# Later weight loads in eight parts, rope groups moved within a tile, and a second pair of PSUM banks for the own latent keys

**Profiler page.** The page is one execution under the profiler, slowest core; times in us unless marked ns, Lnnn a source line. Parts: engine busy times, 40 slices in busy tenths (PEclk is TensorE's granted clock), DMA queues, the critical chain, the costliest instruction groups (busy, mean ns, idle before and its releaser), DMA issues.

```text
span 2916.1 us, 54398 instructions; the slowest of 8 cores (2903.9 to 2916.1 us)
## 1 busy us (share of the span) xinstructions
PE 2723.6 (93%) x18672; PEld 1420.6 (49%) x18672; DVE 1399.1 (48%) x2793; ACT 1406.6 (48%) x2167; POOL 226.9 (8%) x392
## 2 busy tenths in 40 slices
PE   2799998999999999999999999999999689999999
PEld 2444444455555555555555555555555334444444
DVE  5311003555544267777777777777777610000000
ACT  5200003555556577778777778877887410000000
POOL 0000000000000001111111111111111110000000
PEclk9899999999999999999999999999999899999999
DMA  9265434665465168888778778878777986666563
GB/s 268 49 110 106 91 58 122 163 176 147 139 191 171 49 113 148 152 151 140 135 140 147 140 145 149 147 137 142 142 138 142 177 177 143 141 147 142 135 142 91
DMA packets 700969, 404.25 MB, mean 139 GB/s; under 512 B 620256, under 2 KB 640864, under 8 KB 687008
## 3 DMA queue, kind: packets, MB, share of 16 engines
q1 hardware_dynamic: 681696, 305.35, 47.1%
q0 software_dynamic: 19008, 95.43, 19.5%
HBM read 304.97 MB, written 39.85 MB: 118 GB/s over the span
## 4 chain that ended last, share of the span: by engine, by line
PE 76%; DMA 9%; ACT 8%; issue 2%; SPq 2%; ACTq 1%; DVE 1%; DVEq 0%; POOL 0%; POOLq 0%
PE ps L593 15%; PE ps L382 12%; PE ps L518 7%; PE ps L462 7%; PE ps L512 7%; PE ps L536 7%; PE ps L572 6%; DMA probsT<-probs 5%; PE ps L540 5%; PE ps L598 4%; ACT probs L942 3%; PE ps L482 3%; DMA wqrb<-wqr 2%; SPq L1131 1%; ACT xn_b L832 1%
## 5 line engine op out<-in xcount | busy, mean ns | idle before, releaser
L942 ACT ACTIVATE probs<-ps,stats 128x1024 bf16<-128x1024 f32 (+1 forms) x640 | 659.7, 1031 | 102.8 <-DVE stats L786 58.7
L593 PE MATMUL ps<-woutb,attn_cat 128*128 128x512 bf16 x2048 | 456.0, 380 | 0.1
L572 PE MATMUL ps<-vtm,probsT 128*128 128x130 bf16 x4608 | 372.2, 221 | 48.1 <-DMA probsT<-probs 47.1
L536 PE MATMUL ps<-kfm,qnp 128*128 128x512 bf16 x1152 | 357.2, 383 | 32.2 <-ACT probs L942 30.0
L572 PEld LDWEIGHTS ps<-vtm,probsT 128*128 128x128 bf16 x4608 | 303.1, 98 | 154.5 <-issue 98.3
L593 PEld LDWEIGHTS ps<-woutb,attn_cat 128*128 128x128 bf16 x2048 | 200.8, 98 | 243.4 <-issue 3.3
L382 PE MATMUL ps<-xnfmB,wbuf 128*128 128x512 bf16 (+1 forms) x1344 | 291.8, 379 | 1.3 <-DVE xnfmB L663 1.3
L817 DVE TENSOR_TENSOR outb<-ps,xdb 128x512 f32<-128x512 f32 x64 | 44.1, 691 | 513.3 <-PE ps L598 458.1
L790 DVE TENSOR_REDUCE stats<-ps 128x1 f32<-128x1024 f32 x192 | 235.1, 1224 | 99.8 <-PE ps L540 95.7
L518 PE MATMUL ps<-wuvb,ckvfm 128*128 128x256 bf16 x2048 | 266.9, 274 | 0.0
L512 PE MATMUL ps<-ckvfm,wukb 128*128 128x512 bf16 x1024 | 264.1, 381 | 0.4
(11 more groups left out here) (117 smaller groups left out, 2654.7 us busy)
## 6 DMA issues: line engine op xcount, KB each, us to landing
xbuf_b<-xkv SPq DMA_DIRECT2D x48, 1024.0 KB, 7.3
woutb<-wout POOLq DMA_DIRECT2D x15, 2048.0 KB, 15.5
xbuf_a<-xkv SPq DMA_DIRECT2D x16, 1024.0 KB, 16.3
xdb<-xkv SPq DMA_DIRECT2D x64, 256.0 KB, 6.4
out_own<-outb SPq DMA_DIRECT2D x64, 256.0 KB, 4.3
wbuf<-wqd POOLq DMA_DIRECT2D x12, 1024.0 KB, 10.0
wqnb<-wqn POOLq DMA_DIRECT2D x32, 384.0 KB, 6.6
probsT<-probs SPq DMA_TRANSPOSE x640, 3.0
```

The lines of the kernel that those rows point to most:

```text
L536: e.matmul(pair(par)[:, j * 512:(j + 1) * 512], qnp[p % 2][:, (h % 2) * 1024 + qt * 128:(h % 2) * 1024 + (qt + 1) * 128], kfm[p % 2][h % 2 ...
L572: m = e.matmul(bank(4 + i % 2)[:, 0:130], probsT[i % NPT][:, k * 128:(k + 1) * 128], v4[h // 2 % 2][:, 8 * g + k, h % 2, :], start=(k == 0 ...
L593: e.matmul(bank(tt), attn3[:, fc, tt * 128:(tt + 1) * 128], w3[:, k, :], start=(half == 0 and k == 0), stop=False)
L942: e.activation(probs[i % NPR][:, 0:wid], pair(i % 2)[:, 0:wid], ACT.Exp, bias=nm[i % 8], scale=-1.0 if qt in blocks(qt, g) else 1.0).then_ ...
```

**Timings so far.**

| | before |
|---|---|
| time, median of 3 runs | 2921.38 us (2919.99 to 2923.78) |
| profiled execution, its own time | 2917.6 us |
| its span, slowest core (core 0) | 2916.1 us |
| spans of the other cores | 2903.9 to 2914.7 us |
| granted TensorE clock, mean of each core | 0.979 to 0.989 |
| TensorE busy | 2723.6 us, 93% |
| ScalarE busy | 1406.6 us, 48% |
| VectorE busy | 1399.1 us, 48% |
| GpSimd busy | 226.9 us, 8% |
| TensorE's share of the chain that ended last | 76% |
| DMA's and ScalarE's shares of it | 9% and 8% |

**Computes.**

```python
xn = _layernorm(x)                                  # (2, 4096, 4096)
c_q = xn @ w_q_down                                 # 1536
q_nope = (c_q @ w_q_up_nope)                        # 32 heads x 128
q_rope = rope(c_q @ w_q_up_rope)                    # 32 heads x 64
c_kv = xn @ w_kv_down                               # 512, shared by the heads
k_rope = rope(xn @ w_k_rope)                        # 64, shared by the heads
q_lat = einsum('bhsd,hdr->bhsr', q_nope, wuk)
scores = (q_lat . c_kv + q_rope . k_rope) / sqrt(192), causal
out = softmax(scores) @ c_kv, then @ wuv per head, then @ w_out
ffn = sum over 64 experts k of G[:, k] * (xn @ A[k].T) @ B[k], G = softmax of the top 16 router scores
x + out + 2 * ffn
```

**Change tried.** Three things change. A pair's weights of keys and values are loaded in eight parts of 256 columns, each with a DMA of its own, at ticks 14, 17, ... 35 of a pair, where two DMAs at tick 4 loaded them whole (TensorE still waits for all of them in tick 0 of the next pair). The rope groups move from the even fills 2 to 32 to the odd fills 5 to 35, so each is the first fill of a tile, and its transposes R stand between the two halves of that tile's KV instead of behind the next fill. The latent keys of the own tiles 1, 3, 5 and 7 go to banks 0 and 1 instead of 4 and 5, and their products wait for the tile two back instead of the one before.

```diff
@@ class Front
-        self.ropes = list(range(2, 34, 2))
+        self.ropes = list(range(5, 37, 2))
@@
             s += [("T", n, 3), ("KV", n, 0)]
+            if i < 16:
+                s.append(("R", 5 + 2 * i, 0))
             s.append(("KV", n, 1))
@@
     def fill(self):
         self.steps.append(("F", self.nf, 0))
-        if self.nf - 1 in self.ropes:
-            self.steps.append(("R", self.nf - 1, 0))
         self.nf += 1
@@
+        def kv_bank(n):
+
+            return 0 if n < 8 and n % 2 == 1 else 4
@@ def pe_front
-                    if n > 0 and q == 0:
-                        e.wait_ge(s_ck, n)
-                        e.wait_ge(v_kr, n)
+                    kb = kv_bank(n)
+                    if n == 1 and q == 0:
+                        e.wait_ge(ev_p[0], (U_F - 1) // 2 + 1)
+                    if n > 1 and q == 0:
+                        e.wait_ge(s_ck, n if n >= 8 else n - 1)
+                        e.wait_ge(v_kr, n if n >= 8 else n - 1)
@@
-                        e.matmul(bank(4)[:, 0:512], lhs, wkv3[:, dc, 0:512], start=(dc == 0), stop=(dc == 31))
-                        m = e.matmul(bank(5)[:, 0:64], lhs, wkv3[:, dc, 512:576], start=(dc == 0), stop=(dc == 31))
+                        e.matmul(bank(kb)[:, 0:512], lhs, wkv3[:, dc, 0:512], start=(dc == 0), stop=(dc == 31))
+                        m = e.matmul(bank(kb + 1)[:, 0:64], lhs, wkv3[:, dc, 512:576], start=(dc == 0), stop=(dc == 31))
@@ def pe_attention
-            e.wait_ge(ld_wk[0], 32)
+            e.wait_ge(ld_wk[0], 128)
@@
                     if tick % plan.per == 0:
-                        e.wait_ge(ld_wk[a % 2], 32 * (a // 2 + 1))
+                        e.wait_ge(ld_wk[a % 2], 128 * (a // 2 + 1))
@@ def dve_key_rope
-            kr, ct, sn = bank(5)[:, 0:64], ktab[n % 2][:, 0:64], ktab[n % 2][:, 64:128]
+            kr, ct, sn = bank(kv_bank(n) + 1)[:, 0:64], ktab[n % 2][:, 0:64], ktab[n % 2][:, 64:128]
@@ def act_front
-                    e.copy(ckvtm[n % 2][:], bank(4)).then_inc(s_ck, 1)
+                    e.copy(ckvtm[n % 2][:], bank(kv_bank(n))).then_inc(s_ck, 1)
@@ def pool_front
-                if u == U_F + 36:
+                if u == U_F + 38:
@@
-        def pool_load_pair(e, p):
-            if p >= 2:
+        def pool_load_pair(e, p, parts=range(8)):
+
+            if p >= 2 and parts[0] == 0:
                 e.wait_ge(pe_ax, plan.kv_end[p - 2])
-            e.dma_start(out=wukb[p % 2][:], in_=WUK[p]).then_inc(ld_wk[p % 2], 16)
-            e.dma_start(out=wuvb[p % 2][:], in_=WUV[p]).then_inc(ld_wk[p % 2], 16)
+            for k in parts:
+                w, src = (wukb, WUK) if k < 4 else (wuvb, WUV)
+                cols = slice(k % 4 * 256, k % 4 * 256 + 256)
+                e.dma_start(out=w[p % 2][:, cols], in_=src[p][:, cols]).then_inc(ld_wk[p % 2], 16)
 
         def pool_attention(e):
@@
-                if i % plan.per == 4 and p + 2 < H_ // 2:
-                    pool_load_pair(e, p + 2)
+                if i % plan.per in range(14, 38, 3) and p + 2 < H_ // 2:
+                    pool_load_pair(e, p + 2, [(i % plan.per - 14) // 3])
```

**Estimate beforehand.** TensorE, 93% busy, was taken to bound both changed stages: 2921.4 - 25 (front) - 20 (probability waits) + 35 (late last part) = 2911 us, put at 2909 since smaller parts may land sooner; 8 times in 10 within 2889 to 2930.

**Outcome.** The kernel now needs 1.3% more time.

The changed kernel takes 2958.97 us (median of 4 runs, 2956.59 to 2961.95) against 2920.86 us before: ratio 1.0129, 95% interval 1.0112 to 1.0147. It is 1.3% slower, where 2909 us (2889 to 2930) was forecast.

The account below looks back on a forecast made before the run.

Parts of the forecast that it names:

- the front would gain 25 us: Front stage: TensorE's waits for stg, krtm and probably qro, 27.4 us together, should go; 25 us counted as gain.
- the last part would come about 2.5 us late in each of 14 pairs: Attention stage: last 64 KB part, issued about 1600.7, lands at 1603.8, 2.5 us late for each pair: plus 35 us.
- the sum has no term for the clock in the likeliest case: Whole sum: minus 25, minus 20 and plus 35 us, with nothing for a granted clock lowered behind the new waits.
- slower rival: Attention stage: late parts with waits of 3.5 us that also drop the clock, 2945 us; slower overall was given 0.25.
- eight parts would save 20 us of waits for transposed probabilities: Attention stage: of 47.1 us of these waits, 22.7 us lie where pairs are loaded and mostly vanish: minus 20 us.
- The strongest way to be slower: Attention stage: last part a microsecond later, clock falls: 14 times 4.6 is 64 us against 40 gained, 2945 us; slower 0.25.

**Why the prediction was wrong.**

**The main cause.** The changed kernel is 1.3% slower because TensorE waits in tick 0 of 14 pairs for the last of eight weight parts, which is issued only 0.6 us before it is wanted, and because the granted clock falls to half behind nearly all of these waits (behind all 14 on the slowest core, 104 of 112 on the eight cores). With the wait for the value weights alone put four ticks later, and all eight loads left as they are, the kernel took 0.990 of the time before instead of 1.0129. In stage times the attention stage went from 1329.0 to 1396.4 us; 31.7 us of that went when the wait was filled with matmuls that keep the clock up, and another 33.7 when the wait was taken away.

**That the front would gain 25 us: right, a little low.** The waits for stg (14.6 us), krtm (7.6) and qro (5.2) are gone from the trace, against one new wait of 6.2 us for a plain group's result; waits of 3.5 us for the rope weights went too. The first scores come 29.7 us earlier in the mean of the cores, and with whole loads put back at tick 4 the kernel took 0.988 of the time before. On the slowest core that was read for the forecast it is 26.2 us.

**That the last part would come about 2.5 us late in each of 14 pairs, 35 us in all: right.** The trace has 14 waits of 37.1 us together. On the slowest core the last part of a pair landed 3.0 us after its issue in the mean (2.7 to 4.0 us), where 3.1 was estimated. The Trainium skill's page "DMA: Bandwidth & Descriptors", under "Anatomy of one DMA — SWDGE (gpsimd) path", fits such a transfer as about 2.0 us plus its bytes at 436 GB/s, most of it the wait for the completion. By that, as an estimate, 64 KB would take 2.2 us; the shortest of all value parts took 2.7 us and their median 3.4, so the trace agrees in that most of the time doesn't come from the bytes, and the measurement decides on the size.

**That the sum has no term for the clock in the likeliest case: the step that failed most.** It put the clock at nothing for waits of 2.5 us, and gave no reason. It knew a fall of the clock behind a wait of 4.10 us, but used it only for its slower rival, for waits of 3.5 us, and read it too small, as 0.55 for 2.5 us and 1.1 us lost. In the trace before, the clock is still low behind that window (us; busy time and number of instructions of PE, PEld, DVE, ACT and POOL, then granted clock, DMA share and GB/s):

```profile
1621.50:1624.00 2.50, 2.42 (x13) 1.13 (x14) 0.35 (x1) 0.00 (x0) 0.00 (x0) 0.55 1.15 261
1624.00:1625.20 1.20, 1.20 (x7) 0.88 (x6) 1.19 (x1) 0.00 (x0) 0.00 (x0) 0.52 1.22 225
```

That is 2.50 x 0.45 + 1.20 x 0.48 = 1.7 us lost. In the changed kernel the clock fell behind each of the 14 waits of the slowest core, the shortest of 2.36 us. The windows of 2 us behind the second of them have 0.82, 0.50, 0.82 and then 1.00: 0.36 + 1.00 + 0.36 = 1.7 us lost again, and up to 2.9 us are lost behind others:

```profile
1171.35:1173.35 2.00, 1.78 (x13) 0.99 (x14) 0.29 (x1) 0.88 (x2) 0.00 (x0) 0.82 0.01 2
1173.35:1175.35 2.00, 2.00 (x6) 0.54 (x6) 1.13 (x2) 0.72 (x1) 0.60 (x1) 0.50 0.00 0
1175.35:1177.35 2.00, 2.00 (x16) 1.01 (x14) 0.71 (x3) 1.17 (x2) 0.00 (x0) 0.82 0.58 131
```

With the wait filled with ten matmuls the attention stage got 31.7 us shorter, 2.3 a time. The time lost to the clock, summed over that stage, went from 56.4 to 23.4 us (mean of the cores), and all of the difference lies ahead of the last pair, where it went from 36.7 to 3.6 us; the kernel before has 3.0 there. The Trainium skill's page "TensorE: Matmul & The Clock Gate", under "HAM oscillation — how this bites in real kernels", describes a kernel whose wait for a DMA in each tile lowers the clock each time anew; this case's trace agrees, 14 times of 14 on the slowest core and 104 of 112 on all.

**That eight parts would save 20 us of waits for transposed probabilities: wrong.** With the same front, whole loads gave an attention stage of 1329.4 us and the parts, with no late wait, 1331.0. The waits of pairs 1 to 14 were 18.7 and 18.2 us: 10.6 us in the first 20 us of a pair became none, while those from 20 to 60 us grew from 6.1 to 13.7. The bytes beside the transposes are the same, only elsewhere. When the parts went out six ticks earlier, three of them back to back, these waits even grew, to 28.1 us. The forecast also set out from a sum of 47.1 us, of which about 24 lie in the last pair, whose loads of the output weights the change doesn't touch; it had taken those off, but then took nearly all of the rest for gain.

**The strongest way to be slower came in half.** It was late parts plus a fallen clock, put at 2945 us, on the condition that the last part lands a microsecond later and the waits are 3.5 us long. The clock fell, but the part landed no later and the waits were of 2.65 us. Its sum also set 64 us against 40 gained, where the forecast's own gains are 25 + 20; with these it is 2941 us. With the terms as measured in stages (front, late part, clock, and nothing for the transposes) the sum is 2921 - 30 + 34 + 32 = 2957 us, against 2959 measured.

**What to carry to other kernels.**

When a load is split and spread, the time of the last part is set by what its issuing engine does just before, so look up on the timeline of that engine when it really goes out, and compare it with the time at which the consumer wants it, not with tick numbers. Look there too for parts that go out back to back: an even spacing in the program came out as up to three parts at once, because GpSimd was held up by its results, and with three the waits for the transposes grew. Give the pieces semaphores by first use: here one more set of them and a wait four ticks later turned 1.3% slower into 1.0% faster. And price a new idle stretch of TensorE, in an otherwise full stage, with its length plus what the clock does behind it: here that nearly doubled a wait of 2.65 us.

**What was not expected of the hardware.**

- Waits of the same length don't always cost the same clock. On the slowest core it fell to 0.50 behind all 14 waits for weights (2.36 to 3.63 us), on other cores not behind eight of 2.40 to 2.81 us; in the kernel before, it stayed at 1.00 behind waits of 2.12, 2.14 and 2.42 us for probabilities, and fell behind one of 4.10 and, in the last pair, behind another of 2.42. With the whole loads put back it fell behind one of 1.89 us. The waits for weights come behind the light ticks at a pair's end (2.53 us busy in the 3.0 us ahead of the one shown), but no run changed that alone, so what decides stays open.
- A load of key weights of 64 KB on GpSimd's queue took 3.9 us to land beside the transposes (median), one of 256 KB 5.0 us: three quarters of the bytes less saved about a fifth of the time.
- Loading the weights in eight parts moved the waits for transposed probabilities but did not shrink them: 18.7 us with whole loads and 18.2 with parts. With three parts back to back they were 28.1 us.
